# Attention and experts on eight cores: a third of the sorted rows loaded before attention ends, and two transfers issued later

**Trace summary.** The page is one execution under the profiler, slowest core; times in us unless marked ns, Lnnn a source line. Parts: engine busy times, 40 slices in busy tenths (PEclk is TensorE's granted clock), DMA queues, the critical chain, the costliest instruction groups (busy, mean ns, idle before and its releaser), DMA issues.

```text
span 2007.1 us, 46122 instructions; the slowest of 8 cores (1984.3 to 2007.1 us)
## 1 busy us (share of the span) xinstructions
PE 1790.4 (89%) x18239; PEld 1321.4 (66%) x18393; DVE 1115.6 (56%) x2141; ACT 719.2 (36%) x1418; POOL 257.2 (13%) x352
## 2 busy tenths in 40 slices
PE   3899889898899857999999999999999998989882
PEld 2554435777677756889999999999995443434331
DVE  5877877998999830222222222222228876877655
ACT  2453215899789845333333333333330000000000
POOL 3001023200001010111131101010100000111115
PEclk8999989999999978999999999999999999999996
DMA  7769755656787787699979797978554679999998
GB/s 168 108 103 139 191 171 124 137 105 118 117 117 107 126 180 176 135 186 195 166 156 169 155 176 155 171 135 148 105 130 168 232 272 297 310 297 318 306 293 284
DMA packets 123599, 358.64 MB, mean 179 GB/s; under 512 B 21056, under 2 KB 44096, under 8 KB 115520
## 3 DMA queue, kind: packets, MB, share of 16 engines
q0 software_dynamic: 38512, 172.09, 49.3%
q1 hardware_dynamic: 57664, 98.64, 15.6%
q10 hardware_dynamic: 27216, 84.94, 12.5%
HBM read 428.01 MB, written 120.59 MB: 273 GB/s over the span
## 4 chain that ended last, share of the span: by engine, by line
PE 64%; DMA 18%; DVE 10%; issue 4%; ACT 3%; SPq 1%; POOL 0%; ACTq 0%; another core or an unknown queue 0%; DVEq 0%; POOLq 0%
PE pp L832 22%; PE pp L899 8%; PE pp L836 7%; DMA hq<-hid_d 5%; DMA hid_d<-hst 5%; PE pp L605 5%; DVE cmx L1312 5%; PE pp L706 4%; PE pp L657 3%; PE pp L903 3%; DMA xgr<-xg 2%; PE pp L687 2%; PE pp L643 2%; PE pp L809 1%; DMA xt<-x 1%
## 5 line engine op out<-in xcount | busy, mean ns | idle before, releaser
L832 PE MATMUL pp<-w,xgT 128*128 x4928 | 567.7, 271 | 0.0
L832 PEld LDWEIGHTS pp<-w,xgT 128*128 128x128 bf16 x4928 | 471.3, 98 | 42.3
L1376 DVE TENSOR_TENSOR hid<-sil,pp 128x250 bf16<-128x250 f32 x396 | 163.8, 418 | 600.3 <-ACT sil L1046 600.1
L1312 DVE TENSOR_REDUCE cmx<-pp 128x1 f32<-128x512 f32 (+3 forms) x640 | 351.8, 604 | 54.8 <-PE pp L657 32.9
L1009 ACT ACTIVATE pt<-pp 128x512 bf16<-128x512 f32 (+3 forms) x640 | 306.3, 530 | 38.5 <-PE pp L706 21.5
L1046 ACT ACTIVATE sil<-pp 128x250 f32<-128x250 f32 x396 | 149.2, 382 | 428.7 <-PE pp L832 333.3
L1413 DVE TENSOR_TENSOR yac<-yac,pp 128x512 f32<-128x512 f32 x360 | 239.5, 686 | 72.6 <-PE pp L899 56.9
L706 PE MATMUL pp<-qa,ka 128*128 128x128 bf16 x2176 | 225.1, 220 | 19.6 <-ACT qa L994 8.7
L899 PE MATMUL pp<-w,hq 128*128 x876 | 202.9, 386 | 27.9 <-DMA hq<-hid_d 23.4
L657 PE MATMUL pp<-ka,qa 128*128 128x512 bf16 (+3 forms) x549 | 184.9, 350 | 19.9 <-DVE cmx L1312 13.6
L706 PEld LDWEIGHTS pp<-qa,ka 128*128 128x128 bf16 x2176 | 157.9, 98 | 61.8 <-ACT qa L994 13.3
(11 more groups left out here) (177 smaller groups left out, 1968.1 us busy)
## 6 DMA issues: line engine op xcount, KB each, us to landing
w<-w_l POOLq DMA_DIRECT2D x176, 500.0 KB, 17.3
w_b<-w_l POOLq DMA_DIRECT2D x44, 1024.0 KB, 10.8
w<-w_b ACTq DMA_DIRECT2D x41, 1024.0 KB, 9.3
hq<-hid_d SPq DMA_DIRECT2D x72, 512.0 KB, 7.8
y_d<-yac ACTq DMA_DIRECT2D x18, 1024.0 KB, 20.1
hid_d<-hst SPq DMA_DIRECT2D x64, 256.0 KB, 10.5
xg<-zt SPq DMA_DIRECT2D x36, 256.0 KB, 5.4
xgr<-xg SPq DMA_DIRECT2D x36, 256.0 KB, 14.8
```

The source lines that it names most:

```text
L832: r = e.matmul(pp[:, po:po + 2 * HC], xgT[:, xo:xo + 128], w12[c % 2][k][:, bass.ds(v, 2 * HC)], start=k == 0, stop=k == KC - 1)
L1312: e.reduce_max(cm_hc[:, p % 4, h ^ 1, c:c + 1], pp[:, o:o + w], axis=AX.X).then_inc(v_mx, 1)
L1376: e.tensor_tensor(hid[n % 4][:].rearrange("p (j s) -> p j s", j=2)[:, 0:w, 0:HC], sil[n % 2][:].rearrange("p (j s) -> p j s", j=2)[:, 0:w, ...
```

**Timings so far.**

- median of three runs: 2013.34 us (2006.28 to 2041.84)
- the profiled execution: 2009.37 us
- its slowest core (2), span: 2007.1 us; the cores span 1984.3 to 2007.1 us
- TensorE matmul busy: 1790.4 us (89%)
- VectorE, ScalarE, GpSimd busy: 56%, 36%, 13%
- mean granted TensorE clock, core 2: 0.963

**Task.**

```python
def reference(x, Wq, Wk, Wv, Wo, Wg, W1, W2, W3):      # x: 8 x 2048 x 1024; 16 heads of 64; 8 experts, top 2
    xn = layernorm(x)
    # attention
    q, k, v = rotary(xn @ Wq.T), rotary(xn @ Wk.T), xn @ Wv.T
    scores = where(causal, -inf, (q @ k.T) * 64 ** -0.5)          # by head
    attention = (softmax(scores) @ v) @ Wo.T
    # experts, hidden size 2730
    gate_logits = einsum('bsd,ed->bse', xn, Wg)
    top_v, top_i = top_k(gate_logits, 2)
    gating = softmax(where(in top_i, gate_logits, -inf))
    hidden = silu(einsum('bsd,ehd->bseh', xn, W1)) * einsum('bsd,ehd->bseh', xn, W2)
    expert_out = einsum('bseh,edh->bsed', hidden, W3)
    return x + attention + einsum('bsed,bse->bsd', expert_out, gating)
```

**Patch.** Twelve of the 36 blocks of sorted rows get buffers of their own (`xgp`), four in the first half's key tensor and eight where the value weights lay, which is also the first half of `aot`. They are loaded once the first half's last group of scores has been turned and the scatter is complete. The other 24 go through the eight buffers as before, after attention's last product. TensorE turns sorted rows from the first block of attention's result on, and VectorE waits, for the eight `aot` blocks that lie on `xgp`, until those rows are turned. Chunk 1 of W1/W2 is issued when 28 blocks of sorted rows are turned. The stores of `aot` go with chunks 2 to 5. Two semaphores of the Wo copies become one.

```diff
--- before.py
+++ after.py
@@ -75,6 +75,7 @@
 A_XGR = (106496, 108544, 110592, 197120, 199168)
 AORD = ORDER[3:12] + ORDER[0:3] + ORDER[12:16]
 NXG = 8
+NX0 = 12
 NX1 = 16
 
 
@@ -233,6 +234,8 @@
         aot = at("aot", [128, NB * D], BF16, A_AOT)
         xgr = [at(f"xgr{i}", [128, D], BF16, (A_XGR + tuple(A_AO + b * 2048 for b in AORD[0:3]))[i])
                for i in range(NXG)]
+        xgp = [at(f"xgp{j}", [128, D], BF16, (A_KA + j * 2048) if j < 4 else (A_W + (j - 4) * 2048))
+               for j in range(NX0)]
         xgT = at("xgT", [128, KC * SLOTS], BF16, A_XG)
         w12 = [[at(f"w12_{s}_{k}", [128, 16 * HC], BF16, A_W12[s] + k * 4096) for k in range(KC)]
                for s in range(2)]
@@ -263,8 +266,9 @@
         d_x = [sem(f"d_x{g}") for g in range(8)]
         d_wqk, d_wv = [sem(f"d_wqk{i}") for i in range(2)], sem("d_wv")
         d_st, d_k1, d_q1 = [sem(f"d_st{i}") for i in range(2)], sem("d_k1"), [sem(f"d_q1{i}") for i in range(2)]
-        d_wob, d_zero, d_scat = [sem(f"d_wob{i}") for i in range(2)], sem("d_zero"), sem("d_scat")
+        d_wob, d_zero, d_scat = sem("d_wob"), sem("d_zero"), sem("d_scat")
         d_xgr = [sem(f"d_xgr{r}") for r in range(NXG)]
+        d_xgp = sem("d_xgp")
         v_hl = sem("v_hl")
         d_ast, d_wo = sem("d_ast"), [sem(f"d_wo{i}") for i in range(2)]
         d_aor = [sem(f"d_aor{i}") for i in range(8)]
@@ -363,17 +367,24 @@
             for p in range(NB):
                 load_q1(p)
 
+            e.wait_ge(p_s2, group_slot(GR_HALF - 1) + 1)
+            e.wait_ge(d_scat, 16 * 2 * NB)
+            e.wait_ge(p_v, NB)
+            for j in range(NX0):
+                e.dma_start(xgp[j][:], xg[j * 128:(j + 1) * 128, :]).then_inc(d_xgp, 16)
+
             e.wait_ge(p_pv, N_GR)
             e.wait_ge(d_scat, 16 * 2 * NB)
 
             def load_rows(j):
-                if j >= NXG:
+                r = j - NX0
+                if r >= NXG:
                     e.wait_ge(p_xg, j - NXG + 1)
-                elif j >= 5:
-                    e.wait_ge(p_aot, j - 4)
-                e.dma_start(xgr[j % NXG][:], xg[j * 128:(j + 1) * 128, :]).then_inc(d_xgr[j % NXG], 16)
-
-            for j in range(NBLK):
+                elif r >= 5:
+                    e.wait_ge(p_aot, r - 4)
+                e.dma_start(xgr[r % NXG][:], xg[j * 128:(j + 1) * 128, :]).then_inc(d_xgr[r % NXG], 16)
+
+            for j in range(NX0, NBLK):
                 load_rows(j)
 
             for c in range(HCH - NR):
@@ -384,10 +395,11 @@
                     e.dma_start(hid_d[2 * gi:2 * gi + nq, :, c, :].rearrange("q p t -> p q t"),
                                 hst[g % 2][:, 0:nq * 512].rearrange("p (q t) -> p q t", q=nq)
                                 ).then_inc(d_hst[g % 2], 16)
-                if c < 4:
-                    e.wait_ge(v_aot, NB)
-                    e.dma_start(aot_d[:, c * 4096:(c + 1) * 4096],
-                                aot[:, c * 4096:(c + 1) * 4096]).then_inc(d_ast, 16)
+                if 2 <= c < 6:
+                    if c == 2:
+                        e.wait_ge(v_aot, NB)
+                    e.dma_start(aot_d[:, (c - 2) * 4096:(c - 1) * 4096],
+                                aot[:, (c - 2) * 4096:(c - 1) * 4096]).then_inc(d_ast, 16)
                 if c == 10:
                     for i in range(2):
                         e.wait_ge(d_hst[i], 16 * (((c + 1) * NGRP + 1 - i) // 2))
@@ -499,7 +511,7 @@
                     m += 1
                 if p == NB + 2:
                     for i in range(2):
-                        e.dma_start(wo_b[i], wo_l[i]).then_inc(d_wob[i], 16)
+                        e.dma_start(wo_b[i], wo_l[i]).then_inc(d_wob, 16)
                 if NB + 6 <= p < NB + 9:
                     e.wait_ge(p_s2, group_slot(GR_HALF - 1) + 1)
                     for k in range((p - NB - 6) * 2, (p - NB - 5) * 2):
@@ -508,6 +520,7 @@
             for k in range(6, KC):
                 e.dma_start(w12[0][k][:], w12_l[0, k]).then_inc(d_w12[0], 16)
             e.wait_ge(p_aot, NB)
+            e.wait_ge(p_xg, NBLK - NXG)
             for c in range(1, HCH):
                 if c >= 2:
                     e.wait_ge(p_h, NPAIR * (c - 1))
@@ -770,23 +783,29 @@
                 r.then_inc(p_aot, 1)
 
             def turn_rows(j):
-                e.wait_ge(d_xgr[j % NXG], 16 * (j // NXG + 1))
+                if j < NX0:
+                    e.wait_ge(d_xgp, 16 * NX0)
+                    rows = xgp[j]
+                else:
+                    e.wait_ge(d_xgr[(j - NX0) % NXG], 16 * ((j - NX0) // NXG + 1))
+                    rows = xgr[(j - NX0) % NXG]
                 if j >= 2:
                     e.wait_ge(a_xg, j - 1)
                 tp = pp[:, (6 + j % 2) * 512:(7 + j % 2) * 512].bitcast(BF16)
                 for k in range(KC):
-                    r = e.transpose(tp[:, k * 128:(k + 1) * 128], xgr[j % NXG][:, k * 128:(k + 1) * 128], i128b[:])
+                    r = e.transpose(tp[:, k * 128:(k + 1) * 128], rows[:, k * 128:(k + 1) * 128], i128b[:])
                 r.then_inc(p_xg, 1)
 
             e.wait_ge(v_mx, N_GR)
             e.wait_ge(a_ex, N_GR + NI)
+            n_x = 0
             for k in range(NB):
                 turn_heads(k)
-                if k == 3:
+                if k == 0:
                     e.wait_ge(v_ao, 4 * NB)
-                if k >= 4:
-                    turn_rows(k - 4)
-            n_x = NB - 4
+                if k < NX0:
+                    turn_rows(k)
+                    n_x += 1
             while n_x < NX1:
                 turn_rows(n_x)
                 n_x += 1
@@ -1080,7 +1099,7 @@
             for s in range(1, 2 * NG):
                 if s == NG + 1:
                     e.wait_ge(p_y, s * NBLK)
-                    e.wait_ge(d_wob[0], 16)
+                    e.wait_ge(d_wob, 32)
                     e.dma_start(wo[0][:], wo_b[0]).then_inc(d_wo[0], 16)
                     for b in range(3):
                         load_heads(b)
@@ -1092,7 +1111,7 @@
                         load_heads(b)
                 if s == 2 * NG - 1:
                     e.wait_ge(p_y, s * NBLK)
-                    e.wait_ge(d_wob[1], 16)
+                    e.wait_ge(d_wob, 32)
                     e.dma_start(wo[1][:], wo_b[1]).then_inc(d_wo[1], 16)
                     for tb in range(8):
                         e.dma_start(rb2[tb][:], x_in[tb * 128:(tb + 1) * 128, 512:1024]).then_inc(d_rb2[tb], 16)
@@ -1362,6 +1381,8 @@
             for k in range(NB):
                 b = AORD[k]
                 e.wait_ge(p_aot, k + 1)
+                if b < 8:
+                    e.wait_ge(p_xg, 4 + b + 1)
                 e.tensor_copy(aot[:, b * D:(b + 1) * D],
                               pp[:, (k % 4) * 512:(k % 4 + 1) * 512].bitcast(BF16)).then_inc(v_aot, 1)
```

**Predicted.** DMA was taken to bound the stretch from attention's last product to chunk 0's end. Gaining 27 us there, less 4 for chunk 1's weights, plus 2 to 3 for stores, gave 25 off 2010: 1986 us, range 1975 to 2000.

**After the run.** Change in run time: -0.55%.

The changed kernel takes 1994.9 us (median of five runs, four of them between 1990.2 and 1998.1) where the kernel before takes 2009.2 us; the ratio is 0.9945, interval 0.9924 to 0.9966. Timed a second time, in a later session, the ratio was 0.9934 (0.9895 to 0.9973). The change makes the kernel about 0.6% faster, 11 to 13 us by the ratios and 14 us by the medians. The forecast was 24 us.

A forecast was written before the change was run, and what follows sets the result against it.

The forecast's parts named there:

- The direction: Whole kernel: about 1.2% faster; chance 0.04 of faster by over 2%, 0.95 within 2%, 0.01 slower by over 2%.
- the end of chunk 0: Chunk 0, about 44 us long from near 741, ends near 786 us instead of 813.32, a gain of 27 us.
- the wait of chunk 1: Start of chunk 1: its weights, issued near 757 us, land near 784, barely in time; 4 us charged.
- the sum: Whole kernel: all gains and charges together take 25 us off 2010 us.
- The start: Between attention and chunk 0: twelve blocks already in SBUF, turning starts about 20 us earlier, chunk 0 starts near 741 us.
- The credit for moved stores: Around the 15.64 us wait for a hidden store: moving the aot stores spares 2 to 3 us, part coming back later.
- everything behind chunk 1: After chunk 1: bound by TensorE as before, so it moves forward whole.
- The slowest core: Whole kernel: the gain from chunk 0's end at 813.32 us counted toward 25 us off the kernel's 2010 us.
- both row waits: Sorted rows' loads on the chain, 21.75 us before any block is turned and 27.88 us inside chunk 0: both removed.
- the 27.88 us on the chain inside chunk 0: Inside chunk 0, after the first expert matmuls at 754.36 us: a second wait for sorted rows' loads, removed by the change.

**Why the prediction was wrong in size.**

A chunk is one of the 22 pieces of the hidden size, "row loads" are the loads of sorted rows from HBM, and the mean core is the mean of the eight spans over a kernel's executions.

**The main cause of the measured gain** is that chunk 1's eight weight transfers no longer run beside the loads of sorted rows. Before, they were issued near 740 us, when attention's 16 blocks were turned, and from then on the row loads, which TensorE waits for inside chunk 0, landed in 10.9 to 12.2 us (medians of cores 4 to 7, over all row loads), with the slowest at 26.6 to 27.9; on one core the loads issued ahead of the weights had a median of 5.4 us and those beside them 16.8. With one wait added to the kernel before, so that these weights are issued when 28 of the 36 blocks of rows are turned (transposed by TensorE), and nothing else, row loads landed in 4.1 to 4.8 us, chunk 0 took 41.6 us instead of 59.3, and the kernel took 0.9940 of the time, beside 0.9945 and 0.9934 for the whole change; the mean core gained 13.5 us of the 15.4 that it gained with the early blocks added. With the twelve early blocks alone the row loads landed in 16.9 to 19.9 us, chunk 0 stayed at 60.8 us, and the mean core gained 5.1 us. With all of the change but the weights issued eight turned blocks earlier, chunk 0 was back at 56.0 us.

Of the 17.2 us by which chunk 0 became shorter on the mean of eight cores (59.4 to 42.2), TensorE's own waits for rows were 11.8 before; most of the rest is the same matmuls at a higher granted clock (busy 47.5 us at 0.88 before, where TensorE waited several times, and 41.9 us at 0.98 after).

The row loads come through a ring of eight buffers, each free again when its block is turned: with 11 or 12 blocks turned as the weights start, the last 17 or 16 are still to be issued, whether or not the first twelve came early. What counts is how long these take to land. The Trainium skill, page "DMA: Bandwidth & Descriptors", section "Queues, rings and completion order", says that each DMA engine takes turns between the queues it has work for, packet by packet. The landing times of the same 24 loads on the same core, 16.9 us beside the weights and 5.2 us with the weights held back, fit this; the turns themselves are not seen in them.

**What held.** The direction, the end of chunk 0 and the wait of chunk 1 were right. The prediction had chunk 0 end at 786 us; it ended at 780.1 us on the mean of the cores and at 784.5 us on the slowest. It put the gain there at 27 us; on the mean of the cores it is 24.7 us (804.8 to 780.1). That this came so near is partly luck: the start gained less than was put down and chunk 0 itself more (17.2 us, where the sum had 14). It charged 4 us for chunk 1's weights landing late; chunk 1 grew from 35.1 to 39.9 us.

**What failed, term by term.** The step that failed first is the size of the earlier start; two more terms follow. From attention's last product to the last chunk's end the eight cores gained 15.3 us on their mean (20.6 in the second profile of the changed kernel), where the sum had 25.

- The start. The prediction let chunk 0 start 13 us earlier, since twelve blocks would already lie in SBUF. The start after was right: put at 27 us behind attention's last product, measured at 26.0 on the mean of the cores. The start before was wrong: 754 us, 40 us behind attention's last product, is core 2's, which waited for rows longest; the other seven started 28 to 36 us behind it, and the mean was 32.5. So the gain is 6.5 us (8.0 in the second profile), not 13. On core 6 the start then waited for chunk 0's own last two weight transfers, issued at 718 us and landed 22 us later, at 741 us; on three of the eight cores the chain before the start runs through no transfer at all. What earlier weights there would bring was not tried.
- The credit for moved stores. The prediction took 2 to 3 us for storing attention's result two chunks later, and let everything behind chunk 1 move forward whole. Chunks 2 to 21 were 3.5 us longer in one profile and 0.5 us in the other, and with the stores left out they took 664.5 us beside 664.4 with them. The credit is zero within what was measured.
- The slowest core. A gain read from one core was taken off the time of the slowest of eight. In the profiled executions core 2 gained 29.5 us, but core 6, 1.0 us faster than it before, gained 9.9, and then set the time: 2.6 us of it before attention's end, 16.4 us up to the end of chunk 0, less 2.2 us in chunk 1, 3.7 us in the later chunks, and 3.2 us behind them. Over the executions timed beside each other the slowest core gained 12.8 us and the mean core 15.0, so that most of what is missing from the 25 us is missing on the mean core too: the slowest core's ledger was not the typical one.

**What was wrong in the cause, though not in the sum.** The prediction took the removal of both row waits for one effect of the change, with the early blocks as its first part and the weights' later issue as its second, barely in time. The parts are very unequal. The early blocks gave the mean core 5.1 us alone and add 1.9 us, within the scatter, to what the postponed weights give (1978.3 to 1976.4 us, with the stores where they were before); the postponed weights gave 13.5 us alone. The prediction also read the 27.88 us on the chain inside chunk 0 as a wait. TensorE waited 11.9 us for rows there on that core and worked beside the loads for the rest, at a lower granted clock (0.88).

**Open.** The times of the slowest core scatter by 5 to 9 us from run to run (one standard deviation), so that the ratios of the kernels with the early blocks alone and with the postponed weights alone can't be told apart by themselves (0.9946 and 0.9940); their stages and their mean cores can (1986.7 and 1978.3 us), and so can the slowest core's span averaged over the executions (2001.0 and 1992.3 us, before 2008.9). Why the slowest core's span is on average 14 to 17 us above the mean in each of these kernels was not looked into. The stages come from single executions: the kernel before has one profile, with a mean span of 1999.6 us, where its executions timed later average 1990.2 and 1991.8 us. Against that profile the spans of the changed kernel's two are 18.3 and 19.4 us shorter on the mean, while over all executions timed beside each other the mean core gained 15.0 us. Which stage holds the difference is not known.

**What to carry to other kernels.**

A small load that the critical engine waits for, through a short ring of buffers, is priced by its landing time under load. Before loading it earlier, look at which large transfer was issued beside it and whether that one can wait: here one semaphore wait gave 13.5 us on the mean core, and 3 MB of preloading 5.1. Take a gain on several cores from the mean of the cores and then ask which core will be the slowest afterwards; here the core on the page was the one that had waited longest before its first expert matmul.

**What the runs showed that was not expected.**

Taking twelve of 36 loads out of the stretch left its longest wait as it was. The chain's piece for row loads inside chunk 0 was 26.8 us on core 4 of the kernel before and 26.4 us on core 4 with the twelve blocks loaded early; over the eight cores it was 24.6 to 28.2 us and 25.6 to 30.7 us. One added wait for the weights cut the median landing on core 4 to 4.4 us for all 36 loads, beside 11.0 us for the same 36 before and 16.9 us for the 24.
